# Mix stage: the token's mask put on the activations ahead of the second product, experts summed in PSUM, and that product in three fp32r passes

## The diff under test

Each activation block is multiplied by the token's mask before the second product. For this the mask is cut into an upper and a lower fp32r part, transposed, and spread over 128 rows by one matmul per expert with a selector of ones and zeros into the PSUM tile `ps_b`. VectorE multiplies the Gelu's output by it, ScalarE makes the upper fp32r part and GpSimd the lower one. The second product then is three fp32r passes per subtile, and all eight experts and mask x b2 accumulate in the two tiles `ps_f`, read once a chunk. The second weights are cut into two parts once. ScalarE now writes the upper part of the modulated rows, and the transposes, the modulation and the lower part go by halves through one PSUM tile. The activations have four buffers instead of eight, and `up` runs three experts ahead instead of two. The core of the diff:

```diff
+        RING, KM, LOW = 4, 40, 32
+        w2c = [sb(f"w2c{c}", [P, E0, D], F32R) for c in range(2)]
+        b2 = sb("b2", [KM, D])
+        select = sb("select", [KM, E0, F0], F32R)
...
+                def lower_act(i, e):
+                    pool.wait_ge(act_upper, i * E0 + e + 1)
+                    lower_part(nc.gpsimd, act_c[e % RING][1][:, :], act_e[e % RING][:, :], act_c[e % RING][0][:, :]).then_inc(act_cut, 1)
...
+                nc.gpsimd.memset(b2[:, :], 0.0).then_inc(zero_set, 1)
+                nc.gpsimd.memset(select[:, :, :].bitcast(F32), 0.0)
+                pool.drain()
+                for p in (0, LOW):
+                    last = nc.gpsimd.tensor_copy(select[p:p + E0, :, :], keep["ident"][p:p + E0, p:p + E0].unsqueeze(2).to_broadcast([E0, E0, F0]))
+                last.then_inc(zero_set, 1)
...
-                    nc.vector.tensor_tensor(mask[h][:, :, :], pick[:, 0, :, :], pick[:, 1, :, :], ALU.add).then_inc(mask_done, 1)
...
-                def add_expert(i, h, e):
-                    for pair in range(2):
-                        dve.wait_ge(f_done, (i * E0 + e) * 2 + pair + 1)
-                        for j in range(2):
-                            s = 2 * pair + j
-                            last = nc.vector.scalar_tensor_tensor(acc[:, s, :], ps_f[pair][:, j, :], mask[h][:, s, e:e + 1], acc[:, s, :], ALU.mult, ALU.add)
-                        last.then_inc(f_read, 1)
-                    dve.drain()
-
+                    nc.vector.tensor_tensor(mask[:, :, :], pick[:, 0, :, :], pick[:, 1, :, :], ALU.add)
+                    dve.drain()
+                    upper_part(nc.vector, maskw[h][:, :, 0:E0], mask[:, :, :])
+                    dve.drain()
+                    lower_part(nc.vector, maskw[h][:, :, LOW:LOW + E0], mask[:, :, :], maskw[h][:, :, 0:E0]).then_inc(mask_done, 1)
+
+                def weigh(i, e):
+
+                    dve.wait_ge(act_done, i * E0 + e + 1)
+                    dve.wait_ge(spread_done, i * E0 + e + 1)
+                    nc.vector.tensor_tensor(act_e[e % RING][:, :], act_e[e % RING][:, :], ps_b[:, :], ALU.mult).then_inc(weighed, 1)
+
+                def second_parts():
+                    w2f, w2u, w2l = (t[:, :, :].rearrange("p e f -> p (e f)") for t in (w2, *w2c))
+                    upper_part(nc.vector, w2u, w2f)
+                    dve.drain()
+                    lower_part(nc.vector, w2l, w2f, w2u).then_inc(w2_cut, 1)
...
+                        weigh(i, 0)
                         first_variance(b * 2 + (c + 2) // 2, h)
-                        dve.wait_ge(acc_set, i + 1)
-                        add_expert(i, h, 0)
+                        weigh(i, 1)
                         first_norm(i + 2, h, 2 * i + 3)
                         first_residual(i + 1, h1)
-                        add_expert(i, h, 1)
+                        weigh(i, 2)
                         second_variance(h1)
-                        add_expert(i, h, 2)
+                        weigh(i, 3)
                         second_norm(i + 1, h1, 2 * i + 4)
-                        add_expert(i, h, 3)
-                        upper_rows(i + 1, h1)
-                        add_expert(i, h, 4)
+                        weigh(i, 4)
+                        weigh(i, 5)
+                        weigh(i, 6)
                         best_two(i + 1)
-                        add_expert(i, h, 5)
+                        weigh(i, 7)
                         two_weights(i + 1)
                         routing(h1)
-                        add_expert(i, h, 6)
-                        add_expert(i, h, 7)
 
                         dve.wait_ge(x2_done, i)
-                        nc.vector.tensor_tensor(scaled[:, :, :], acc[:, :, :], g_back[:, :].unsqueeze(1).to_broadcast([P, SUB, D]), ALU.mult).then_inc(scaled_done, 1)
+                        dve.wait_ge(f_done, i + 1)
+                        for k in range(2):
+                            last = nc.vector.tensor_tensor(scaled[:, 2 * k:2 * k + 2, :], ps_f[k][:, :, :], g_back[:, :].unsqueeze(1).to_broadcast([P, 2, D]), ALU.mult)
+                        last.then_inc(scaled_done, 1)
...
+                def upper_act(i, e):
+                    act.wait_ge(weighed, i * E0 + e + 1)
+                    nc.scalar.copy(act_c[e % RING][0][:, :], act_e[e % RING][:, :]).then_inc(act_upper, 1)
...
+                def spread(i, h, e):
+                    pe.wait_ge(weighed, i * E0 + e)
+                    nc.tensor.matmul(ps_b[:, :], select[:, e, :], maskT[h][:, :], start=True, stop=True).then_inc(spread_done, 1)
+
                 def down(i, e):
-                    pe.wait_ge(act_done, i * E0 + e + 1)
-                    for pair in range(2):
-
-                        pe.wait_ge(f_read, (i * E0 + e) * 2 + (pair - 1 if e else 0))
-                        for j in range(2):
-                            s = 2 * pair + j
-                            last = nc.tensor.matmul(ps_f[pair][:, j, :], act_e[e][:, s * P:(s + 1) * P], w2[:, e, :], start=True, stop=True)
+                    pe.wait_ge(act_cut, i * E0 + e + 1)
+                    for s in range(SUB):
+                        for n, (a, r) in enumerate(CUTS):
+                            last = nc.tensor.matmul(ps_f[s // 2][:, s % 2, :], act_c[e % RING][a][:, s * P:(s + 1) * P], w2c[r][:, e, :],
+                                                    start=False, stop=(e == E0 - 1 and s % 2 == 1 and n == 2), skip_group_check=True)
+                    if e == E0 - 1:
                         last.then_inc(f_done, 1)
...
                         pe.wait_ge(mask_done, i + 1)
+                        nc.tensor.transpose(ps_a[1][0:E0, 0, 0:P], maskw[h][:, 0, 0:E0].bitcast(F32), keep["ident"][:, :])
                         for s in range(SUB):
-                            last = nc.tensor.transpose(ps_a[1][0:E0, s // 2, (s % 2) * P:(s % 2 + 1) * P], mask[h][:, s, :], keep["ident"][:, :])
+                            last = nc.tensor.transpose(ps_a[1][0:KM, s // 2, (s % 2) * P:(s % 2 + 1) * P], maskw[h][:, s, :].bitcast(F32), keep["ident"][:, :])
                         last.then_inc(mT_done, 1)
                         pe.wait_ge(mT_out, i + 1)
+                        spread(i, h, 0)
+                        pe.wait_ge(scaled_done, i)
                         for s in range(SUB):
-                            last = nc.tensor.matmul(ps_a[s // 2][:, s % 2, :], maskT[:, s * P:(s + 1) * P], b2[:, :], start=True, stop=True)
-                        last.then_inc(b2_done, 1)
-                        up(i, h, 2)
+                            nc.tensor.matmul(ps_f[s // 2][:, s % 2, :], maskT[h][:, s * P:(s + 1) * P].bitcast(F32), b2[:, :],
+                                             start=(s % 2 == 0), stop=False, skip_group_check=True)
+                        up(i, h, 3)
+                        spread(i, h, 1)
+                        project(i + 1, m1, h1, b + (c + 1) // CPB)
+                        spread(i, h, 2)
                         down(i, 0)
-                        up(i, h, 3)
-                        project(i + 1, m1, h1, b + (c + 1) // CPB)
+                        up(i, h, 4)
+                        spread(i, h, 3)
                         down(i, 1)
-                        up(i, h, 4)
+                        up(i, h, 5)
+                        spread(i, h, 4)
                         down(i, 2)
-                        up(i, h, 5)
+                        up(i, h, 6)
+                        spread(i, h, 5)
+                        normed_rows(i + 1, 0)
                         down(i, 3)
-                        up(i, h, 6)
-                        normed_rows(i + 1)
+                        normed_rows(i + 1, 1)
+                        up(i, h, 7)
+                        spread(i, h, 6)
                         down(i, 4)
 
                         pe.wait_ge(x1_done, i + 2)
                         router(i + 1, h1)
-                        up(i, h, 7)
+                        spread(i, h, 7)
+                        up(i + 1, h1, 0)
                         down(i, 5)
-                        up(i + 1, h1, 0)
+                        up(i + 1, h1, 1)
                         down(i, 6)
-                        up(i + 1, h1, 1)
+                        up(i + 1, h1, 2)
                         down(i, 7)
```

More of the change, by code:

```diff
@@ L854, in mix_phase @@
         mcur = sb("mcur", [P, 2 * KD])
-        act_e = [sb(f"act{e}", [F0, T]) for e in range(E0)]
-        acc = sb("acc", [P, SUB, D])
+        act_e = [sb(f"act{e}", [F0, T]) for e in range(RING)]
+        act_c = [[sb(f"actc{e}{c}", [F0, T], F32R) for c in range(2)] for e in range(RING)]
         scaled = sb("scaled", [P, SUB, D])
@@ L862, in mix_phase @@
         pick = sb("pick", [P, 2, SUB, E0])
-        mask = [sb(f"mask{h}", [P, SUB, E0]) for h in range(2)]
-        maskT = sb("maskT", [E0, T])
+        mask = sb("mask", [P, SUB, E0])
+        maskw = [sb(f"maskw{h}", [P, SUB, KM], F32R) for h in range(2)]
```

(146 more changed lines are left out.)

6 lines of the change are left out of this document (3 added, 3 removed).

## The computation

```python
router_logits = x @ router_w + router_b
routing_weights = jax.nn.softmax(router_logits, axis=-1)
top_k_weights, top_k_indices = jax.lax.top_k(routing_weights, TOP_K)
top_k_weights = top_k_weights / jnp.sum(top_k_weights, axis=-1, keepdims=True)
routing_mask = jnp.zeros_like(routing_weights).at[b_idx, t_idx, top_k_indices].set(top_k_weights)
h1 = jnp.einsum('btd,nde->btne', x, W1) + b1
h1 = jax.nn.gelu(h1, approximate=False)
out_per_expert = jnp.einsum('btne,nef->btnf', h1, W2) + b2
output = jnp.sum(out_per_expert * routing_mask[..., None], axis=-2)
```

## Baseline

| | value |
|---|---|
| median of 3 runs | 5166.71 us |
| the profiled execution's own time | 5169.55 us |
| its span | 5168.0 us |
| mean granted TensorE clock | 0.942 |
| PE busy | 4759.2 us (92%) |
| DVE busy | 4100.0 us (79%) |
| ACT busy | 3331.6 us (64%) |
| POOL busy | 1205.8 us (23%) |
| accumulations of the mix stage, first to last start | 2978.5 to 3596.3 us |

### Profiler output for the unedited kernel

The page is one execution under the profiler, slowest core; times in us unless marked ns, Lnnn a source line. Parts: engine busy times, 40 slices in busy tenths (PEclk is TensorE's granted clock), DMA queues, the critical chain, the costliest instruction groups (busy, mean ns, idle before and its releaser), DMA issues. The chain is left out here.

```text
span 5168.0 us, 107063 instructions
## 1 busy us (share of the span) xinstructions
PE 4759.2 (92%) x34645; PEld 2540.1 (49%) x34645; DVE 4100.0 (79%) x6722; ACT 3331.6 (64%) x6421; POOL 1205.8 (23%) x1151
## 2 busy tenths in 40 slices
PE   5869999999999999999999599997799999767998
PEld 4623333333333333333333277776466666555666
DVE  5789999999999999999999677877677778681000
ACT  2438888888888888888888422322477777642111
POOL 1111111111111111111111233333343434352223
PEclk8969999999999999999999799998799999958999
DMA  4931222222222122221122211111000000144442
GB/s 158 350 59 42 46 54 43 46 41 46 51 43 52 39 43 51 53 43 42 39 52 52 66 46 37 37 49 58 21 27 25 24 28 21 53 162 143 148 144 100
DMA packets 236713, 340.08 MB, mean 66 GB/s; under 512 B 60215, under 2 KB 170034, under 8 KB 227612
## 3 DMA queue, kind: packets, MB, share of 16 engines
q1 hardware_dynamic: 220032, 275.39, 22.0%
q0 software_dynamic: 16192, 58.43, 3.1%
HBM read 205.62 MB, written 136.18 MB: 66 GB/s over the span
## 5 line engine op out<-in xcount | busy, mean ns | idle before, releaser
L719 DVE TENSOR_REDUCE at_mxp<-at_ps_m 128x2 f32<-128x1024 f32 x2092 | 2525.4, 1222 | 62.7 <-PE at_ps_m L772 41.0
L692 ACT ACTIVATE at_prob<-at_ps_s 128x512 f32<-128x512 f32 x4100 | 2227.2, 596 | 317.3 <-PE at_ps_s L762 283.9
L782 PE MATMUL at_ps_o<-at_prob,at_vs 128*32 128x256 f32 x16384 | 1310.4, 391 | 13.9 <-ACT at_osum L698 13.9
L762 PE MATMUL at_ps_s<-at_qs,at_ks 51*128 51x512 f32 x4100 | 1034.7, 499 | 2.7 <-ACT at_prob L692 2.7
L772 PE MATMUL at_ps_m<-at_ks,at_qs 49*128 49x512 f32 x4184 | 857.1, 405 | 51.4 <-DMA at_ks<-t_alibi 36.0
L762 PEld LDWEIGHTS at_ps_s<-at_qs,at_ks 51*128 51x128 f32 x4100 | 384.0, 183 | 851.0 <-ACT at_prob L692 850.4
L782 PEld LDWEIGHTS at_ps_o<-at_prob,at_vs 128*32 128x32 f32 x16384 | 322.8, 108 | 775.5 <-ACT at_prob L692 389.1
L564 POOL TENSOR_TENSOR at_total<-at_total,at_minus 128x16 f32<-128x16 f32 x65 | 189.6, 2917 | 1125.6 <-DMA at_total<-at_osum 1125.6
L772 PEld LDWEIGHTS at_ps_m<-at_ks,at_qs 49*128 49x128 f32 x4184 | 402.9, 189 | 75.2 <-DVE at_mxp L719 37.9
L2488 ACT ACTIVATE ex_hid<-ex_ps_h,ex_b 128x512 f32<-128x512 f32 x128 | 87.9, 687 | 387.8 <-PE ex_ps_h L2504 371.3
L1222 PE MATMUL mi_ps_f<-mi_w,mi_act 128*128 128x256 f32 x1024 | 262.2, 402 | 17.7 <-DVE mi_acc L1072 17.1
(11 more groups left out here) (310 smaller groups left out, 5863.2 us busy)
## 6 DMA issues: line engine op xcount, KB each, us to landing
t_parts<-pr_parts SPq DMA_DIRECT2D x64, 512.0 KB
ex_w<-in_fw SPq DMA_DIRECT2D x32, 1024.0 KB
at_ks<-t_parts SPq DMA_DIRECT2D x102, 256.0 KB
t_buf<-at_blank POOLq DMA_DIRECT2D x64, 384.5 KB, 3.2
at_qs<-t_parts SPq DMA_DIRECT2D x96, 256.0 KB
at_vs<-t_v SPq DMA_DIRECT2D x17, 1024.0 KB
ex_rest<-t_buf SPq DMA_DIRECT2D x16, 1026.0 KB
t_v<-pr_vaug SPq DMA_DIRECT2D x64, 256.0 KB, 5.4
```

Of the source, the lines that this page charges most:

```text
L692: nc.scalar.activation(prob[0 if up is None else (t + 1) % 2][:, j, :], ps_s[bank][:, :], ACT.Exp).then_inc(s_read, 1)
L719: nc.vector.tensor_reduce(out[:, s4, k + i, 2 * pair:2 * pair + 2], ps_m[i][:, :, :], AX.X, ALU.max).then_inc(mx_read, 1)
L762: nc.tensor.matmul(ps_s[bank][:, :], ks[s][a:a + QROWS, j // 2, t1 * P:(t1 + 1) * P], qs[s][a:a + QROWS, j // 2, c * T:(c + 1) * T], start ...
L782: last = nc.tensor.matmul(ps_o[32 * j:32 * j + 32, q0:q1], vs[s][:, t, 32 * j:32 * j + 32], prob[t % 2][:, j, q0:q1], start=(t == 0 and ha ...
```

## On the chip

The edit cost 0.88% of the run time.

| | before | after |
|---|---|---|
| median (4 runs each) | 5168.34 us (5165.42 to 5182.94) | 5213.5 us (5203.78 to 5222.33) |
| ratio to before, 95% interval | | 1.0088 [1.0066, 1.011] |
| profiled execution's span | 5168.0 us | 5202.2 us |
| start of the first final scaling in mix | 3010.6 us | 3018.7 us |
| mean time of a chunk, over 15 of them | 39.08 us | 40.64 us |

The change made the kernel 0.9% slower; the forecast was 0.3% faster. In the two profiled executions 34.2 us lie between the spans: 1.9 us before the stage starts, 6.2 us more from there to the end of the first chunk, 15 x 1.56 = 23.4 us in the loop, and 2.8 us behind it (each part is rounded). (The profiled execution is the fastest of the four.)

The account below looks back on a forecast made before the run. The prediction took TensorE's own work to bound the mix stage. From 5166.7 us it took 11 us for TensorE's work and 11 us for stalls and added 6 us ahead of the loop: 5151 us, range 5103 to 5192 us.

Parts of the forecast that it names:

- Where TensorE sets the end: Mix stage, 16 chunks of about 39 us: TensorE, busy 36.7 us of each 39, sets the end, with short waits.
- The second product in three passes saves 0.3 us an expert: TensorE's second product: twelve fp32r passes of 256 columns take 1.4 us instead of 1.74, saving 2.6 us a chunk.
- The rival that the loads don't hide: Second product: a pass costs 0.165 us, the product 2.0 instead of 1.74, giving 5226 us; slower by over 0.2%: 0.28.
- Eight spreadings at 0.23 us, 1.8 us a chunk: TensorE in the mix loop: eight added spreading matmuls of 512 columns cost 0.23 us each, 1.8 us a chunk.
- The net of TensorE's work: TensorE in mix: 2.6 us saved against 1.8 us spreading and 0.1 us transpose, 0.7 us less a chunk.
- Stalls give 0.7 us a chunk: TensorE's waits in mix: fewer VectorE accumulations against a longer path, net gain 0.7 us a chunk, 11 us in all.
- A stall of 1 to 2 us behind the second norm: Mix loop: VectorE's second norm between two weightings, with one spreading buffer, should make a stall of 1 to 2 us.
- About 6 us ahead of the loop: Before the mix loop: cutting the second weights, the zeroing and the selector add about 6 us.
- the three preparations: Ahead of the mix loop: the cut of the second weights, the zeroing and the selector, about 6 us together.
- The sum: Whole kernel: 5166.7 - 11 - 11 + 6 = 5151 us, from TensorE's work, stalls and preparations.

## Afterwards

### Why the prediction was wrong

**The main cause.** The kernel became slower (5213.5 us against 5168.34 us, ratio 1.0088 [1.0066, 1.011]) because TensorE's work in a chunk at full clock rose from 34.56 to 36.35 us instead of falling by 0.7 us. It rose because each spreading matmul (the one that spreads an expert's mask over 128 rows) has weights of 40 rows between neighbours of 128 rows. TensorE then doesn't load ahead: its loads stand still for 0.37 us before the spreading and 0.25 us after it, and an expert takes 3.46 us instead of 3.11 us. With only the 40 rows padded to 128 by zeros, TensorE's work in a chunk at full clock fell to 33.79 us, and the kernel took 5184.68 us, ratio 1.0037. Doubling the 40-row matmul added 0.23 us and no gap between the two, so it is the change of rows and not the small matmul that costs. The Trainium skill, TensorEngine Tiling (Array Packing), Key Properties, says that changing the tiling mode, not just the tile, drains TensorE. The trace agrees if 40 rows count as another mode than 128. The spreading was run with 40 and with 128 rows only, so from how many rows on the gaps go is open.

**The second limit.** The gaps are not the whole of the lost time. A stall behind VectorE's second norm, which GpSimd's work makes longer, is nearly as long a path. With the rows padded, TensorE waited 2.95 us a chunk behind that norm instead of 1.29 us, and chunks at full clock still took 37.9 us on average, against 38.3 us in the changed kernel and 36.8 us before. How the lost time divides between the two is not shown, because the granted clock differed between the runs.

**Where TensorE sets the end.** The prediction said that TensorE's own work bounds the stage. Right for the changed kernel. It would not have held for the kernel that the prediction had in mind: with the gaps gone, TensorE waited for VectorE's weighting 2.95 us a chunk.

**The second product in three passes saves 0.3 us an expert.** Right in size. It takes 1.54 us from load to load in steady rhythm on 128 rows (1.4 us was forecast), and the first product beside it 1.27 us: 2.81 us together, against 3.11 us before. With the plain fp32 product put back, TensorE's work rose by 2.0 us a chunk, 0.25 us an expert. The rival that the loads don't hide, at 5226 us, gave a time near the measured one by a mechanism that didn't occur, so that nearness is luck: a pass took 0.128 us and not 0.165 us.

**Eight spreadings at 0.23 us, 1.8 us a chunk.** This is the step that failed. 0.23 us is right for 512 columns between matmuls of the same rows; with 40 rows the gaps come on top, and the padding, which also reached the small mask x b2 product and the mask's transposes, took 2.6 us a chunk away. The net of TensorE's work was forecast as 0.7 us less, and was 1.8 us more; with the rows padded it was 0.8 us less.

**Stalls give 0.7 us a chunk.** Wrong as well, but smaller. TensorE's waits that the profile puts down to another engine went from 2.23 to 2.11 us a chunk on average. A stall of 1 to 2 us behind the second norm was foreseen and came with 1.2 us; what was not priced is that VectorE's second norm itself grows, to 4.4 us, when GpSimd has 24 us of work a chunk instead of 14.

**About 6 us ahead of the loop.** Right in size: 6.2 us more from the start of the stage to the end of its first chunk, of which 5.3 us had passed when the first second product began. What each of the three preparations costs was not measured.

**The sum.** The loop was to gain 1.4 us a chunk and lost 1.56: of the 3.0 us between, about 2.5 us are TensorE's work and 0.6 us the stalls. The clock is no part of it: it stood at half for 4.78 us a chunk both before and after.

**What hid behind the main cause.** With the padding to 128 rows and, besides, GpSimd's 2.4 us base addition moved away from the second norm, the kernel took 5150.37 us, ratio 0.9968 [0.9953, 0.9983]. That is the time that was forecast for the change itself, but it came by luck: the forecast was a loop 1.4 us a chunk shorter, and at equal clock this variant's loop is as long as before. What it gained is that the clock never fell to half in its loop. Either step alone leaves the kernel slower than before: 1.0037 for the rows, 1.0078 [1.005, 1.0106] for the move. Without seven of the eight spreadings, experts weighted by the first one's mask, the ratio was 1.0038 [1.002, 1.0055], no better than the padding alone.

| one profiled execution of each | mean chunk | clock at half, a chunk | chunk without the half clock |
|---|---|---|---|
| kernel before | 39.08 us | 4.78 us | 36.8 us |
| the change | 40.64 us | 4.78 us | 38.3 us |
| rows padded to 128 | 38.92 us | 2.28 us | 37.9 us |
| base addition later, 40 rows | 40.02 us | 6.60 us | about 37 us, an estimate |
| both | 36.71 us | 0 us | 36.7 us |

The last column is the mean of the chunks at full clock: one for the kernel before, three for the change, five for the padding and all 15 for both. The kernel with the move alone had no such chunk. Its figure is an estimate: 1.6 us are taken off for each stretch of 3.41 us at half clock, which is what one cost in the kernel before. With the move alone TensorE's wait for the weighting fell from 1.29 to 0.02 us a chunk, so most of what the loop had lost came back, and more time at half clock took it away again.

### What to carry to other kernels

When a small matmul is put between large ones, look at its rows as well as its columns: pad its contraction to the neighbours' height with zeros, which costs no columns, and look for "issue" gaps in front of its weight load and of the next one. Price a helper on a side engine by what it does to the engine beside it, not only by its own time: the same 2.4 us of GpSimd work cost 2 us of VectorE's time at one place of the order and nothing that set the end at another. After the first limit is taken away, ask which wait comes next before the whole saving is put into the sum. Where variants lie within one per cent, compare the time at half clock in their loops before the difference is put down to the edit.

### What the runs showed of the hardware that was not expected

- The gaps around one 40-row matmul of 512 columns: 0.37 us before and 0.24 to 0.25 us after its load at full clock. Issued twice in a row: 0.37 us before the first, none between, 0.36 us after the second. With 128 rows there were none.
- VectorE's norm of four 128x256 instructions, SBUF to SBUF, took 1.38 us where GpSimd stood still at the stage's start, 2.35 us beside a 1.29 us GpSimd instruction, and 4.40 us beside a 1.27 us and a 2.42 us one. In the changed kernel the first two of the four took 1.38 and 2.48 us and the last two 0.40 us each; each of the first two began just after a GpSimd instruction had begun, and ended 0.15 us after that one's end. GpSimd's own 2.4 us addition took 2.34 us at the quiet start, so VectorE waited and GpSimd hardly did. The Trainium skill, SBUF — State Buffer, "SBUF: two separate sides", says that the port pair which both engines share is an exclusive lock and not split bandwidth. The trace agrees: by these times GpSimd held it and VectorE got one instruction in for each of GpSimd's.
- Stretches of half clock (1.2 GHz) of 3.41 us or twice that came in 14 of 15 chunks of the kernel before, beginning 1.6 to 2.5 us after the start of the final scaling, while TensorE worked at the mask x b2 product or the product after it; a chunk took 36.8 us with none, 38.4 us with one and 40.1 us with two. In the profile of the fastest variant none came in the loop, though TensorE waited longer there (2.64 us a chunk against 2.23 us). With only the base addition moved they were more, 29 stretches in 15 chunks against 21. Why is left open; no run was made for it.
